# High and low parts of a turned probability tile made by one 1024-column operation each

### Which function is being tuned?

```python
qk = jnp.einsum('bnld,bnmd->bnlm', qr, kr) + mask
attn = jax.nn.softmax(qk, axis=-1)
out = jnp.einsum('bnlm,bnmd->bnld', attn, vr)
out = jnp.swapaxes(out, 1, 2).reshape(B, H, W, -1) + lepe   # lepe: 5x5 depthwise convolution of v
return out @ wo.T + bo
```

### What was edited?

The counts of the semaphores `s_t`, `s_hi` and `s_lo` go by tile and not by half tile: one `ACT.Copy` writes the high part of all 1024 columns, one `scalar_tensor_tensor` the low part, and the eight transposes of a tile are announced together and start together, once the low part of the tile before is complete. The buffers and the order of each engine's work stay.

```diff
@@ -597,12 +597,10 @@
 
             def step(t, b, j, jn, first, last):
                 def high(i):
-                    for h in range(2):
-                        act.wait_ge(s_t, t * 2 * NQ + (2 * i + h + 1) + FREE)
-                        if h == 0:
-                            act.wait_ge(s_pv, t * NQ + max(i - 1, 0) + FREE)
-                        nc.scalar.activation(pt_hi[:, i % 2, h * HALF:(h + 1) * HALF], pt[:, h, :], ACT.Copy,
-                                             scale=P_SCALE).then_inc(s_hi, 1)
+                    act.wait_ge(s_t, t * NQ + (i + 1) + FREE)
+                    act.wait_ge(s_pv, t * NQ + max(i - 1, 0) + FREE)
+                    nc.scalar.activation(pt_hi[:, i % 2, :], pt[:].rearrange("p a n -> p (a n)"), ACT.Copy,
+                                         scale=P_SCALE).then_inc(s_hi, 1)
 
                 def tap_products(k):
                     r, c = k // KS, k % KS
@@ -633,7 +631,7 @@
                         high(i - LAG)
                     if i < NQ:
                         act.wait_ge(s_min, t * NQ + (i + 1) + FREE)
-                        act.wait_ge(s_t, t * 2 * NQ + max(2 * (i - 2), 0) + FREE)
+                        act.wait_ge(s_t, t * NQ + max(i - 2, 0) + FREE)
                         nc.scalar.activation(prob[:, i % 3, :], ps[:, i % 2].rearrange("p a n -> p (a n)"), ACT.Exp, scale=-1.0,
                                              bias=neg_max[:, i:i + 1], accum_out=rowsum[:, i:i + 1]).then_inc(s_exp, 1)
                     if i == 2 and not first:
@@ -728,21 +726,20 @@
 
                 def transposes(i):
                     pe.wait_ge(s_exp, t * NQ + (i + 1) + FREE)
-                    for h in range(2):
-                        if i == 0:
-                            pe.wait_ge(s_ota, t * 2 + FREE)
-                        else:
-                            pe.wait_ge(s_lo, t * 2 * NQ + (2 * i - 1 + h))
-                        for k in range(4):
-                            c = (4 * h + k) * P
-                            mm = nc.tensor.transpose(pt[:, h, k * P:(k + 1) * P], prob[:, i % 3, c:c + P], ident[:])
-                        mm.then_inc(s_t, 1)
+                    if i == 0:
+                        pe.wait_ge(s_ota, t * 2 + FREE)
+                    else:
+                        pe.wait_ge(s_lo, t * NQ + i)
+                    for k in range(NK):
+                        mm = nc.tensor.transpose(pt[:, k // 4, k % 4 * P:(k % 4 + 1) * P],
+                                                 prob[:, i % 3, k * P:(k + 1) * P], ident[:])
+                    mm.then_inc(s_t, 1)
 
                 def values(i):
                     h, g = i // NK, i // 4
                     if i % 4 == 0:
                         pe.wait_ge(s_on, t * 4 + g + FREE)
-                    pe.wait_ge(s_lo, t * 2 * NQ + (2 * i + 2))
+                    pe.wait_ge(s_lo, t * NQ + (i + 1))
                     for k in range(NK):
                         for r in range(2):
                             nc.tensor.matmul(pv[:, i % 4], pt_hi[:, i % 2, k * P:(k + 1) * P], v_nat[:, k, h, r, :],
@@ -755,7 +752,7 @@
                 def turn_outputs(p):
 
                     pe.wait_ge(s_on, p * 4 + 4 + FREE)
-                    pe.wait_ge(s_lo, p * 2 * NQ + 2 * NQ)
+                    pe.wait_ge(s_lo, p * NQ + NQ)
                     for h in range(2):
                         for k in range(4):
                             mm = nc.tensor.transpose(pt[:, h, k * P:(k + 1) * P], o_nat[:, 4 * h + k, :], ident[:])
@@ -885,11 +882,9 @@
                         done[0] += 1
 
                 def low(i):
-                    for h in range(2):
-                        dve.wait_ge(s_hi, t * 2 * NQ + (2 * i + h + 1))
-                        nc.vector.scalar_tensor_tensor(pt_lo[:, i % 2, h * HALF:(h + 1) * HALF], pt[:, h, :], P_SCALE,
-                                                       pt_hi[:, i % 2, h * HALF:(h + 1) * HALF],
-                                                       ALU.mult, ALU.subtract).then_inc(s_lo, 1)
+                    dve.wait_ge(s_hi, t * NQ + (i + 1))
+                    nc.vector.scalar_tensor_tensor(pt_lo[:, i % 2, :], pt[:].rearrange("p a n -> p (a n)"), P_SCALE,
+                                                   pt_hi[:, i % 2, :], ALU.mult, ALU.subtract).then_inc(s_lo, 1)
 
                 def group(g):
 
```

### What did one profiled run look like?

How to read it: one execution, slowest core, us unless ns; L and a number is a source line. 1 busy time by engine, 2 the same in 40 slices (tenths; PEclk the granted TensorE clock), 3 DMA queues, 4 the chain that set the end, 5 groups by cost and what they waited for, 6 DMA issues and landing times.

```text
span 4145.0 us, 103908 instructions
## 1 busy us (share of the span) xinstructions
PE 3726.3 (90%) x35768; PEld 2352.3 (57%) x35768; DVE 3507.1 (85%) x4933; ACT 2989.2 (72%) x4572; POOL 2242.2 (54%) x972
## 2 busy tenths in 40 slices
PE   3999899998899989999899998999989998999988
PEld 1566546665466654566556665566655666456654
DVE  4899959999599995999859998699977999689994
ACT  3788747887487874888758886588856888478873
POOL 2565535655365653656525665456544665446553
PEclk9999999999999999999999999999999999999999
DMA  7555545555455445555455454555535555355553
GB/s 270 197 173 187 180 146 171 174 187 177 148 180 179 165 169 169 163 189 175 161 165 193 168 181 149 171 183 181 203 116 189 175 173 212 113 191 182 182 185 105
DMA packets 223064, 722.68 MB, mean 174 GB/s; under 512 B 31168, under 2 KB 31424, under 8 KB 218560
## 3 DMA queue, kind: packets, MB, share of 16 engines
q1 hardware_dynamic: 213952, 684.41, 49.5%
q0 software_dynamic: 8832, 34.61, 2.1%
HBM read 555.84 MB, written 34.60 MB: 142 GB/s over the span
## 4 chain that ended last, share of the span: by engine, by line
PE 33%; DVE 30%; issue 27%; ACT 6%; DVEq 2%; DMA 1%; ACTq 0%; POOL 0%; SPq 0%; POOLq 0%
PE pj L690 10%; PE ps L816 9%; DVE pt_lo L890 7%; DVE dw L882 7%; PE pt L738 6%; DVE ps L929 6%; PE pv L748 3%; PE ps L725 3%; ACT pt_hi L604 2%; DVE kq L842 2%; DVE kq L837 2%; PE pv L751 1%; DVE kq_lo L846 1%; DVE neg_max L929 1%; ACT prob L637 1%
## 5 line engine op out<-in xcount | busy, mean ns | idle before, releaser
L536 POOL TENSOR_TENSOR dw_all<-dw_all,tap 128x1024 f32<-128x1024 f32 x576 | 1456.9, 2529 | 816.6 <-ACT tap L614 812.0
L690 PE MATMUL pj<-xraw,w_sb 128*128 128x512 f16 x5292 | 1307.9, 385 | 109.6 <-ACT kq L568 52.5
L637 ACT ACTIVATE prob<-ps,neg_max 128x1024 f32<-128x1024 f32 x768 | 860.4, 1120 | 376.1 <-DVE neg_max L929 367.9
L890 DVE SCALAR_TENSOR_TENSOR pt_lo<-pt,pt_hi 128x512 f16<-128x512 f32 x1536 | 986.2, 682 | 155.8 <-ACT pt_hi L604 155.0
L738 PE MATMUL pt<-ident,prob 128*128 128x128 f32 x6144 | 875.1, 282 | 179.8 <-DVE pt_lo L890 177.9
L929 DVE CUSTOM_DVE_ANT_0 ps<-ps,mask_sb 128x1024 f32<-128x1024 f32 x768 | 940.9, 1226 | 13.5 <-PE ps L725 6.8
L738 PEld LDWEIGHTS pt<-ident,prob 128*128 128x128 f32 x6144 | 699.0, 143 | 440.9 <-DVE pt_lo L890 341.9
L604 ACT ACTIVATE pt_hi<-pt 128x512 f16<-128x512 f32 x1536 | 838.4, 598 | 108.5 <-PE pt L738 101.7
L690 PEld LDWEIGHTS pj<-xraw,w_sb 128*128 128x128 f16 x5292 | 505.8, 99 | 607.0 <-ACT kq L568 72.0
L614 ACT ACTIVATE tap<-v_pad,dw_cols 128x1024 f32<-128x1024 f32 x672 | 786.3, 1172 | 0.0
L882 DVE SCALAR_TENSOR_TENSOR dw<-v_pad,dw_cols,dw 128x1024 f32<-128x1024 f32 x480 | 634.2, 1321 | 1.7
(11 more groups left out here) (72 smaller groups left out, 3127.3 us busy)
## 6 DMA issues: line engine op xcount, KB each, us to landing
mask_sb<-mask_in SPq DMA_DIRECT2D x768, 512.0 KB, 3.8
kq_swap<-kq SPq DMA_DIRECT2D x196, 256.0 KB, 2.5
w_sb<-w_scr SPq DMA_DIRECT2D x50, 768.0 KB, 6.3
xraw<-xt_in SPq DMA_DIRECT2D x18, 1536.0 KB, 11.7
k_hihi<-kq_hi SPq DMA_DIRECT2D x196, 128.0 KB, 2.3
k_lolo<-kq_lo SPq DMA_DIRECT2D x196, 128.0 KB, 2.4
x_res<-xt_in SPq DMA_DIRECT2D x96, 256.0 KB, 2.9
out_t<-out_sb POOLq DMA_DIRECT2D x96, 256.0 KB, 3.0
```

The costliest lines, as they stand in the source:

```text
L536: nc.gpsimd.tensor_tensor(dw_all[:], tap[:, 0] if k == 1 else dw_all[:], dw[:] if k == DW_AT else tap[:, n % 2], ALU.add).then_inc(s_add, 1)
L637: nc.scalar.activation(prob[:, i % 3, :], ps[:, i % 2].rearrange("p a n -> p (a n)"), ACT.Exp, scale=-1.0, bias=neg_max[:, i:i + 1], accum ...
L690: mm = nc.tensor.matmul(pj[:], w_sb[:, n, k, s, :], xn[:, k, m, h * HALF:(h + 1) * HALF], start=(y == 0), stop=(y == PER - 1))
L890: nc.vector.scalar_tensor_tensor(pt_lo[:, i % 2, h * HALF:(h + 1) * HALF], pt[:, h, :], P_SCALE, pt_hi[:, i % 2, h * HALF:(h + 1) * HALF], ...
```

### How long did it take before?

| what | value |
|---|---|
| median of three runs | 4147.1 us (4145.66 to 4151.65) |
| the profiled execution, its time and its span | 4146.67 us, 4145.0 us |
| TensorE busy (matmuls) | 3726.3 us, 90% |
| VectorE busy | 3507.1 us, 85% |
| ScalarE busy | 2989.2 us, 72% |
| GpSimd busy | 2242.2 us, 54% |
| chain that ended last | TensorE 33%, VectorE 30%, issue 27%, ScalarE 6% |

### What was expected?

VectorE and TensorE share the limit where the change acts. About 3.2 us in each of 48 steps is 154 us, less up to 40 saved and less what queued work hides, taken as 85 us: 4232 us, range 4155 to 4320.

### Did it help?

Change in run time: +3.9%.

The changed kernel takes 4310.3 us (4308.6 to 4312.9), the kernel before beside it 4147.9 us. The ratio is 1.0391, with a 95% interval of 1.0373 to 1.0409: 3.9% slower, or 162 us, which is 3.4 us in each of 48 steps. The time lies in the predicted range, near its upper end (4320), and 78 us above the predicted time.

The account below looks back on a forecast made before the run.

Parts of the forecast that it names:

- The end of a step: At each step's end, turn, high part and whole low part run in sequence: 1.6 us lost per step.
- The head of a step: At each step's head, with less other work beside the chain, an estimated 0.6 us is lost per step.
- The middle: In mid-step, half a microsecond lost in two of six places where ScalarE also copies out a projection: 1 us.
- The saving: One 1024-column low part saves 0.05 us for each of 768 tiles, at most 40 us, only where VectorE limits.
- what queued work hides: Last deduction from the summed loss, for queued work covering the longer chain; given no size of its own, leaving 85 us.

### Why was the prediction right, and where its sum was not?

**Main cause.** The kernel became 162 us slower because three engines pass one tile of turned probabilities around (TensorE turns, ScalarE writes the high part, VectorE the low part, and only then may TensorE turn the next), and the change made each wait for the other's whole tile. With the operations of before left as they were and the waits alone moved to whole tiles, the kernel took 4375.4 us, 228.6 us more than before; making the operations wide brought 65.1 us of that back. The loss shows at the head and at the end of a step, the work for one image and pair of heads: with the first two and the last three of a step's sixteen tiles back in halves, 152.5 of the 162 us were gone. Some 58 of them came by a detour: the delay at the head made an operation of VectorE's convolution (a tap) start just behind an add on GpSimd, and it took 3.33 us in place of 1.28.

**What bounds the kernel.** The prediction said that in mid-step TensorE turns a tile every 3.73 us without waiting for the buffer, and that the chain stands open at the head and the end of a step. This held in the main. The turns of tiles 2 to 6 were 3.73 us apart in the kernel before, and TensorE did not wait for the buffer there, but before the turns of tiles 7 and 8 it stood still for 0.33 and 0.55 us on average. Splitting just the last three tiles of a step gave back 57.3 us, and the eleven tiles in the middle, wide while both ends were in halves, left the time 10.2 us (0.29%) above that of before.

**The end of a step.** Forecast: 1.6 us, from turn, high and low part in sequence (its own figures, a next low part at 2193.3 in place of 2192.10 and 0.5 us more behind it, make 1.7). Measured: the links run end to end as forecast (low part at 2345.63 us, turn at 2347.00, high at 2348.10, next low at 2349.16 in the trace after), and the three last tiles by halves are worth 57.3 us / 48 = 1.2 us a step. The mechanism was right and the term a little large: it was charged in all 48 steps, and the eight with the output projection lost nothing (145.1 us before, 145.0 after). Over the other 40 it is 1.4 us.

**The head of a step.** Forecast: 0.6 us. The delay itself was sized well: the first low part starts 7.8 us into a step in place of 7.2. With the last three tiles in halves, the first two in halves as well (4157.8 us) were 35 us better than GpSimd's add held back (4192.8 us), 0.7 us a step, which is about this term. But the delay was followed no further than to the next low part. VectorE's fourth convolution tap starts 0.4 us later; it used to start 0.26 us ahead of an add on GpSimd and now starts 0.1 us behind it; in all 32 middle steps it takes 3.33 us in place of 1.28. Holding GpSimd's add back until the tap is done made the changed kernel 58.4 us faster (4251.9 us). This is a term that the sum lacked.

The Trainium skill, page "SBUF — State Buffer", section "SBUF: two separate sides", says that a VectorE instruction with two SBUF inputs shares a pair of SBUF ports with a GpSimd instruction that reads SBUF, and that the one which starts first keeps the pair for its whole length while the other is blocked. The trace agrees: the tap has two SBUF inputs, it ended 1.08 us after GpSimd's add had ended (2297.49 and 2296.41 us), nearly the 1.28 us that it takes undisturbed, and with the order turned round the add took 3.24 us in place of 2.36.

**The middle.** Forecast: 1 us, from places where ScalarE also copies out a projection. The eleven middle tiles wide, with both ends in halves, cost 10.2 us in all or 0.2 us a step, net of what their wider operations save. With GpSimd held, the low part of tile 11 came 1.1 us later than before, the 0.5 us of the head included. The trace shows where TensorE stands still for the low part in the middle: before the turns of tiles 7 and 8, first in the kernel before, then in the changed one.

```profile
2232.07 1.26 PE L738 MATMUL pt<-ident,prob 128*128 128x128 f32 x8 [0.34 <-DVE pt_lo L890]
2237.30 1.25 PE L738 MATMUL pt<-ident,prob 128*128 128x128 f32 x8 [0.55 <-DVE pt_lo L890]
```

```profile
2316.46 1.06 PE L734 MATMUL pt<-ident,prob 128*128 128x128 f32 x8 [1.13 <-DVE pt_lo L886]
2322.05 1.06 PE L734 MATMUL pt<-ident,prob 128*128 128x128 f32 x8 [1.53 <-DVE pt_lo L886]
```

At the first, VectorE's low part stands behind its product with the cosines for the next step (2.85 us, from 2311.18). At the second, ScalarE's high part stands behind the high part of the rotated q or k (from 2318.68), for which ScalarE had already waited 0.55 us after its copy of a projection. So there the work on the rotation comes last and not the copy; that the copies cost time elsewhere was not tried.

**The saving.** Forecast: at most 40 us, only where VectorE is the limit. Measured at equal handover: 65.1 us. The instructions shrank about as forecast (low part 1.29 to 1.22 us a tile, high part 1.10 to 1.02 us), but the low and the high part lie on the chain, so the shorter high part counts as well: the prediction saw it gain about as little as the low part, but its sum left it out.

**What failed in the sum.** The likeliest time was 78 us too low, by two steps. The larger is the head of a step, followed no further than to the next low part: the meeting of the tap with GpSimd's add, 58 us, is in no term. The other is the discount for "what queued work hides". The terms, 154 us less 40, gave 114, and a further 29 us were taken off without a row that shows them, which left 85. Measured was 162 us, and 104 without the meeting: about 10 us less than the terms, not 29. Even these 10 need not be hidden work, as the single terms were off by as much (the end of a step 77 us forecast and 57 measured, which is net of what three wide tiles save; the saving 40 forecast and 65 measured). The direction and the range held because the chain was laid out link by link. That the time stayed inside the range although a term of 58 us was missing is in part luck: it lies 10 us below the upper bound.

**Which engine's part matters.** With only VectorE's low part made wide and ScalarE's high part left in halves the kernel took 4288.1 us, 140 us above before. The Trainium skill, page "Perfetto Trace Analysis", section "Optimizing Scalar/DVE Operations", puts both sides: larger operations help if the engine is saturated, and breaking instructions up may let work finish sooner if the engine only causes bubbles on others. Here both effects stand in one kernel, with VectorE busy for 85% of the span: the wide operations saved 65 us, and the handover by whole tiles cost 229 us.

### What carries over to other kernels?

Merging two operations saves a little time in each pair, here 0.06 us for a low part and 0.08 for a high part; it costs the overlap of every engine that used the first half, and that is to be paid wherever the buffer's ring (write, read, read, free) has no other work beside it to cover the longer chain. Before merging, put the lengths of the ring one behind another and hold them against the other work between two uses, separately for the head, the middle and the end of a loop; where only the ends are uncovered, keep halves there. Then follow the delay one step further, to the next pair of VectorE and GpSimd instructions that start within half a microsecond of each other: who is first can be worth 2 us.

### What did the runs show of the hardware?

An added wait made a kernel 58 us faster, as it put GpSimd's add beside a VectorE operation that reads one operand from PSUM (2.37 us for the add, 1.23 for the mask operation) and not beside a tap with both operands in SBUF. The order of start is very even: the distance between the two was between 0.09 and 0.11 us in all 32 middle steps, and 0.24 to 0.27 us the other way round before, so a shift of 0.35 us flipped all of them at once. It can go either way: in the image's last step the kernel before had a tap of 3.42 us in all eight images, which started 0.01 us behind an add of GpSimd, and the changed kernel had none of that length. That this is part of why that step lost nothing was not tried. One 1024-column low part took 1.22 us and two of 512 columns 1.29 us; one high part 1.02 us and two 1.10 us.
